# A layer of Mamba, attention and routed experts: attention, experts and last norms put into one block, with routing in two parts

**Trace summary.** One profiled execution on the slowest core, in us unless ns is written; L12 is line 12 of the kernel. 1 busy time (PEld: TensorE's weight loads), 2 busy tenths in 40 slices (PEclk: granted clock), 3 DMA queues, 4 the chain that ended last, 5 costly groups with the idle time before them and its releaser, 6 DMA issues. The chain is left out here.

```text
span 1041.2 us, 18849 instructions
## 1 busy us (share of the span) xinstructions
PE 749.1 (72%) x5297; PEld 505.1 (49%) x5298; DVE 649.8 (62%) x1639; ACT 504.0 (48%) x987; POOL 393.9 (38%) x500
## 2 busy tenths in 40 slices
PE   5788887887482669989898988888710999997000
PEld 3565666555352334535353544443310999997000
DVE  3888888896265747858586869772150454554585
ACT  3566555542171036545455555565400666675144
POOL 1233332233210012353535354644543355554254
PEclk8989988888595569989899999996855899999555
DMA  1000000000185312342424242312011222220241
GB/s 43 16 21 26 26 6 25 26 16 11 58 280 159 116 49 65 94 110 71 113 75 117 71 115 82 87 49 68 21 41 53 73 84 81 73 83 29 83 121 41
DMA packets 87082, 72.34 MB, mean 69 GB/s; under 512 B 10931, under 2 KB 78138, under 8 KB 87006
## 3 DMA queue, kind: packets, MB, share of 16 engines
q1 hardware_dynamic: 81726, 60.29, 20.7%
q0 software_dynamic: 5280, 11.13, 3.3%
HBM read 44.05 MB, written 22.12 MB: 64 GB/s over the span
## 5 line engine op out<-in xcount | busy, mean ns | idle before, releaser
L1350 ACT ACTIVATE pb<-psB 128x512 f32<-128x512 f32 (+1 forms) x352 | 186.2, 558 | 187.5 <-PE psB L1629 182.7
L1414 DVE TENSOR_REDUCE mx<-psB 128x1 f32<-128x384 f32 (+3 forms) x352 | 208.2, 633 | 92.8 <-PE psB L1611 92.5
L1609 PE MATMUL psB<-kx,qx 72*128 72x384 bf16 (+3 forms) x512 | 145.7, 336 | 19.2 <-DMA kx<-k_parts 19.1
L1629 PE MATMUL psB<-qx,kx 75*128 75x256 bf16 (+3 forms) x512 | 132.4, 320 | 29.5 <-DMA qx<-mparts 24.2
L1310 POOL TENSOR_SCALAR_AFFINE_SELECT pb<-pb 128x512 f32<-128x512 f32 x128 | 81.1, 639 | 162.7 <-ACT pb L1350 162.0
L1644 PE MATMUL psB<-pb,vx 128*32 128x512 f32 (+3 forms) x1024 | 104.3, 481 | 13.7 <-POOL pb L1310 13.7
L1611 PE MATMUL psB<-hide,ident 128*128 128x128 bf16 x512 | 109.7, 239 | 0.0
L1880 POOL DMA_INDIRECT results<-y_e,dest x72 | 70.0, 972 | 78.8 <-DVE y_e L1947 71.9
L1629 PEld LDWEIGHTS psB<-qx,kx 75*128 75x128 bf16 x512 | 44.9, 102 | 110.0 <-ACT pb L1350 52.7
L1940 DVE TENSOR_TENSOR pre<-psE,biases 128x512 f32<-128x512 f32 x72 | 49.8, 691 | 56.2 <-PE psE L1978 49.9
L1986 PE MATMUL psE<-w2s,gT 128*128 x576 | 80.0, 282 | 4.3 <-ACT gT L1909 4.3
(11 more groups left out here) (246 smaller groups left out, 1334.1 us busy)
## 6 DMA issues: line engine op xcount, KB each, us to landing
qx<-q_parts SPq DMA_DIRECT2D x96, 96.0 KB
kx<-k_parts SPq DMA_DIRECT2D x96, 96.0 KB
hin<-slots SPq DMA_DIRECT2D x72, 64.5 KB
ys<-results SPq DMA_DIRECT2D x16, 256.0 KB, 3.1
q_parts<-qpart SPq DMA_DIRECT2D x8, 384.0 KB
k_parts<-kpart SPq DMA_DIRECT2D x8, 384.0 KB
xin<-in_L_attn_X SPq DMA_DIRECT2D x8, 256.0 KB
x_rows<-x1o SPq DMA_DIRECT2D x8, 256.0 KB
```

The costliest lines, as they stand in the source:

```text
L1350: nc.scalar.activation(pb[step % PBUF][:, h0:h0 + heads, 0:width], src, ACT.Exp).then_inc(exp_ready, 2 if u == NEXP - 1 else 1)
L1414: nc.vector.tensor_reduce(mx[:, h0:h0 + heads, qt], ps[:, S_BANK + u % banks, 0:heads * width].rearrange("p (h n) -> p h n", n=width), AX. ...
L1609: nc.tensor.matmul(out, qx[q][0:QK_ROWS, h0 + j, qt * P:(qt + 1) * P], kx[q][0:QK_ROWS, h0 + j, 0:width], start=True, stop=False)
L1629: ins = nc.tensor.matmul(ps[:, E_BANK + u % E_BANKS, j * width:(j + 1) * width], kx[q][0:MAX_ROWS, 4 * g + h0 + j, kt * P:(kt + 1) * P], q ...
```

**Timings so far.**

| what | value |
|---|---|
| runs | 1035.17, 1040.55, 1047.82 us; median 1040.55 us |
| profiled execution | 1042.99 us; span in the profile 1041.2 us |
| granted TensorE clock, mean | 0.83 of full speed |
| busy share: PE, DVE, ACT, POOL | 72%, 62%, 48%, 38% |
| Mamba and the projection of q, k, v | 0 to 322 us |
| attention: row 0's maxima; eight rows; tail of row 7 and plan | 322 to 374; 374 to 748; 748 to 800 us |
| experts; last norms | 800 to 968; 968 to 1041 us |

**Computes.**

```python
x1 = mamba(X) + X                              # then a norm without gain; (8, 512, 128), f32
q, k, v = split(x1 @ w_qkv)                    # 16 heads of 8 features
att = softmax(causal(q @ k.T / sqrt(8))) @ v @ w_o
h = layernorm(x1 + att) * g1 + b1
gates, experts = top2(softmax(h @ wg))         # 2 of 8 experts for each token, gates sum to 1
for each token and each of its two experts e:
    y += gate * (gelu(h @ w1[e] + bb1[e]) @ w2[e] + bb2[e])      # 128 -> 512 -> 128
out = layernorm(x1 + layernorm(h + y) * g2 + b2)
```

**Change tried.**

- **One block.** Attention, experts and last norms become `attention_and_experts`: two barriers go, the expert loop is unrolled, and buffers of the later parts lie over dead ones of the earlier.
- **First loads on two queues.** SP issues row 0's twelve loads of q; ACT's queue issues row 0's twelve of k, then all 24 of row 1, which stood on SP's queue ahead of row 0's maxima.
- **Slots.** Copies, heads, divisions, `split max` and the like get slots of their own (`PLACES`); PV_LAG is 5; three of a row's scatters move into the second row after it, and the scatters wait for the whole choice. In row 7 the mask is added by PE (one more 128-column matmul for each of 64 diagonal heads) and POOL masks nothing.
- **Routing in parts.** Rows 0 to 5 and rows 6 and 7 are planned apart, with 55 + 23 = 78 tiles in place of 72. The first plan runs in row 7's slots. Fills are SP's direct DMAs at a place read from the table. A slot's payload carries the destination and the gate.
- **Weights.** w2 is loaded in rows 1 and 2, biases in row 3, w1 in row 7 after the fills.
- **Beats.** In beat n PE does up(n+2), down(n), turn(n+4); ACT turned(n+3), gelu(n+1), and the gate times result(n-1), in place of the w1 copy; DVE bias(n+2) and result(n); POOL the store of n-2; POOL and DVE copy w1 in turn; SP loads tile n+8. The offsets are read from the table by the engines, a beat ahead on DVE and POOL. Beats -5 to -1 stand in row 7's last slots.
- **Row 7's tail** stands in beats 0 to 36 (`TAIL`).
- **Norms** of rows 0 to 5 start at beats 61, 64, 68, 71, 75, 78, those of rows 6 and 7 at 82 and 83, fifteen steps each. The sums are two plain additions, as the gate is applied before. x1 + b2 is now computed by POOL in `mamba_layer` (`shift`) and stored in DRAM.

```diff
-PV_LAG = 4
+PV_LAG = 5
+PLACES = [("copy last pv", 0, 5), ("last heads", GROUPS - 1, 6), ("last divide", GROUPS - 1, 7), ("out", 0, 8), ("copy out", 0, 9),
...
+          ("max rows", 0, 38), ("copy pv", 2, 38), ("split max", 0, 39), ("heads", 2, 41), ("divide", 2, 42)]
+CHAIN_AT = [23 + i // 2 for i in range(14)] + [33, 33, 34, 34, 35, 35, 36]
+SCATTER_AT = [37, 38, 40, 41, 43, 44, 46, 47]
+PLAN_AT = [6 + i // 2 for i in range(PLAN)]
+EARLY_BEATS = {39: -5, 40: -4, 41: -3, 42: -2, 43: -1}
+TAIL = {"copy last pv": 1, "last heads": 1, "last divide": 2, "out": 2, "copy out": 3, "wo": 3, "residual": 4, "rstd": 4, "normalise": 5,
+        "gain": 5, "turn h": 8, "copy h": 9, "logits": 10, "gate": 16, "ranks": 16}
+TAIL_CHAIN = [11 + i // 3 for i in range(14)] + [17 + i // 3 for i in range(CHAIN - 14)]
+TAIL_SCATTER = [20 + i for i in range(TOPK * TILES)]
+TAIL_PLAN = [20 + i // 3 for i in range(PLAN)]
+TAIL_FILL = [29 + e for e in range(E)]
+NORM_AT = [FIRST_TILE[1] + 6 + 7 * b // 2 for b in range(SPLIT)] + [JOBS + 4 + i for i in range(BATCH - SPLIT)]
...
         @block.sync
             for g in range(GROUPS):
-                load_group(sp, 0, 0, g)
+                for s in range(PARTS):
+                    load_q(sp, 0, 0, g, s)
...
-            for g in range(GROUPS):
-                load_group(sp, 0, 1, g)
             load_v(sp, 0, 1)
             store_max(sp, 0, 0)
...
+            sp.wait_ge(e_ps, (BATCH - 1) * NEXP)
+            for e in range(E):
+                fill(0, e)
+            sp.wait_ge(s_ps, (BATCH - 1) * NMAX)
+            for e in range(E):
+                sp.dma_start(w1s[:, e * F:(e + 1) * F], w1[e]).then_inc(w1_loaded, 16)
+            ahead = 8
+            for j in range(ahead):
+                load_tile(j)
...
         @block.gpsimd
+                    elif what == "beat":
+                        if n % 2 == 0 and 0 <= n + 4 < JOBS:
+                            copy_w1(pool, nc.gpsimd, n + 4, at_w1[n + 4])
...
+                        if 0 <= n - 2 < JOBS:
+                            store_result(n - 2)
...
         @block.scalar
+            for g in range(GROUPS):
+                for s in range(PARTS):
+                    load_k(act, 0, 0, g, s)
+            for g in range(GROUPS):
+                load_group(act, 0, 1, g)
...
+                        if 0 <= n + 3 < JOBS:
+                            turned(n + 3)
+                        if 0 <= n + 1 < JOBS:
+                            gelu(n + 1)
+                        if 0 <= n - 1 < JOBS:
+                            gate_result(n - 1)
...
         @block.vector
+                        if 0 <= n + 2 < JOBS:
+                            bias(n + 2)
+                        if 0 <= n < JOBS:
+                            result(n)
+                        if n % 2 == 1 and 0 <= n + 4 < JOBS:
+                            copy_w1(dve, nc.vector, n + 4, at_w1[n + 4])
+                        if n % 2 == 0 and 0 <= n + 5 < JOBS:
+                            at_w1[n + 5] = find_w1(dve, n + 5)
+                        if 0 <= n + 3 < JOBS:
+                            find_bias(n + 3)
```

More of the change, by code:

```diff
@@ L323, in body @@
                 xw_step(row, 2)
+                if not first:
+                    shift(it * 2 + p - 1)
                 if not last:
@@ L329, in _ @@
             norm(Row(BATCH // 2 - 1, 1))
+            shift(BATCH - 1)
         @block.scalar
@@ L1135, in attention_layer, with wait, offset, part @@
         x1_rows = x1_dram.rearrange("b (t p) d -> b p t d", p=P)
+        x1b_rows = x1b_dram.rearrange("b (t p) d -> b p t d", p=P)
         v_rows = v_dram.rearrange("b (t p) d -> b p t d", p=P)
+        def wait(eng, sem, value):
+            if value > 0:
+                eng.wait_ge(sem, value)
+        def offset(eng, row, j, bound):
+            return eng.value_load(table[0:1, row, j:j + 1], min_val=0, max_val=bound)
+        def part(b):
+            return 0 if b < SPLIT else 1
         def times(it, p):
@@ new lines, in _ @@
+            ahead = 8
+            for j in range(ahead):
+                load_tile(j)
+            for row, (what, n) in [(b, item) for b in (BATCH - 1, BATCH) for item in SCHEDULES[b]]:
+                if what == "beat" and 0 <= n < JOBS - ahead:
+                    load_tile(n + ahead)
+                elif what == "gain" and row == BATCH:
+                    copy_h(sp, end, 1)
+                elif what == "fill" and row == BATCH:
+                    fill(1, n)
+                elif what == "load norm":
+                    load_norm(n)
+                elif what == "store":
+                    sp.wait_ge(o_ready, n + 1)
+                    sp.dma_start(out.rearrange("b (t p) d -> b p t d", p=P)[n],
+                                 o[n % NORM_RING][:, :, :]).then_inc(out_stored[n % NORM_RING], 16)
@@ L1316, in body @@
                         spread_v(pool, it, p + 1)
-                    elif what == "last norm" and not first:
+                    elif what == "rstd" and not first:
                         norm(it, p - 1)
-                    elif what == "last gain" and not first:
+                    elif what == "gain" and not first:
                         gain(it, p - 1)
@@ new lines, in second_norm @@
+            def second_norm(b, half):
+                q = b % NORM_RING
+                act.wait_ge(shift_ready[1], b + 1)
+                wait(act, out_stored[q], 16 * (b // NORM_RING))
+                for t in range(2 * half, 2 * half + 2):
+                    ins = nc.scalar.activation(o[q][:, t, :], rl[q][:, t, :], ACT.Identity, bias=shift[1][q][:, t:t + 1],
+                                               scale=lrs[1][q][:, t:t + 1])
+                if half:
+                    ins.then_inc(o_ready, 1)
@@ L1386, in body @@
                         oT_copy(before, GROUPS - 1)
-                    elif what == "last out" and not first:
+                    elif what == "copy out" and not first:
                         oT2_copy(before)
-                    elif what == "turn h" and not first:
+                    elif what == "copy h" and not first:
                         hT_copy(it, p - 1)
@@ new lines, in down @@
+            def down(j):
+                if j == 0:
+                    pe.wait_ge(moe_loaded, E * 16)
+                at = at_w2[j]
+                pe.wait_ge(g_ready, j + 1)
+                wait(pe, y_ready, since(j, y_bank))
+                for c in range(FC):
+                    ins = nc.tensor.matmul(ps[:, y_bank(j), 0:D], gT[j % 2][:, c, :], w2s[:, bass.ds(at + c * D, D)],
+                                           start=(c == 0), stop=(c == FC - 1))
+                ins.then_inc(y_ps, 1)
@@ new lines, in body @@
+            def body(it, p, first, last, items):
+                row, before, after = Row(it, p), Row(it, p - 1), Row(it, p + 1)
+                for what, n in items:
+                    if what == "beat":
+                        if 0 <= n + 2 < JOBS:
+                            up(n + 2)
+                        if 0 <= n < JOBS:
+                            down(n)
+                        if 0 <= n + 1 < JOBS:
+                            find_w2(n + 1)
+                        if 0 <= n + 4 < JOBS:
+                            turn(n + 4)
+                    elif what == "exp":
@@ L1727, in body @@
                         heads(before, n)
-                    elif what == "last out" and not first:
+                    elif what == "out" and not first:
                         out_proj(before)
-                    elif what == "last norm" and not first:
+                    elif what == "wo" and not first:
                         out_proj2(before)
                     elif what == "turn h" and not first:
-                        pe.wait_ge(otok_ready, row(2 * GROUPS, 2))
+                        if it * 2 + p < BATCH:
+                            pe.wait_ge(otok_ready, row(2 * GROUPS, 2))
                         turn_h(it, p - 1)
```

1045 lines of the change are left out of this document (484 added, 561 removed).

**After the run.** Faster: a run takes 7.9% less time than it did.

The kernel became faster: 960.5 us by the median of four runs (954.63 to 965.99), 1043.28 before in the same comparison; the ratio is 0.921, with a 95% interval of 0.912 to 0.931. The forecast was 940, its range 912 to 988. The profiled run took 956.43 us, 86.6 less than that of before, where the sum of the forecast had 102.5.

What follows compares the result with a forecast made beforehand. PE bounds attention's rows and the middle of the experts, chains of dependent steps and barriers the stretches between and behind; -76 - 12.5 - 14 - 2 + 2 = -102.5 from 1042.99 gives 940 us, range 912 to 988.

Steps and rivals of the forecast that it cites:

- Part 1: From row 7's last product to the end (tail, experts, last norms): 217 us for 293, so -76 us.
- Part 2: Start of attention: row 0's maxima stores no longer wait behind row 1's loads, first exponent product earlier, -12.5 us.
- Part 3: Attention rows 0 to 6: new slots remove a third of PE's idle time, 2 us per row, -14 us.
- Part 4: Row 7: masking matmuls +4, early beats +3, PE idle time -9 as POOL's masking goes, in sum -2 us.
- Part 5: Mamba: one more addition per row on POOL and a store, only the eighth unhidden, +2 us.
- (a): Rival: POOL and DVE stretch each other and bind the beats from the start, 2.4 us each, 980 us; chance 0.17.
- (b): Rival: attention doesn't move, as first loads are bound by transfer and waits only shift, 967 us; chance 0.10.
- (c): Rival: the last norms aren't hidden, six rows run behind the beats, 955 us; chance 0.06.
- (d): Rival: the granted clock keeps TensorE at its lower level through all 80 beats, slower at 1067 us; chance 0.05.

Runs made afterwards that it cites:

- e4: Against the changed kernel, all copies of w1 on DVE and none on POOL; 963.4 us in one execution.
- e10: Against the changed kernel, SP loads w1 at the start of row 7, ahead of row 6's copies of h and the fills; 962.1 us in one execution.
- e2: Against the changed kernel, row 0's loads in pairs and row 1's behind them, all on SP's one queue; 969.5 us in one execution.
- e3: Against the changed kernel, the experts' bias loads moved from row 3's end to row 7, behind row 6's residual input; 959.4 us in one execution.
- c3: Changed kernel with biases in row 7, w1 before fills, w1's copies and last gain on DVE, plan in slots 0 to 8; 941.1 us median, ratio 0.905.
- e8: Against the changed kernel, the gain of the last norms on DVE and no longer on POOL; 952.4 us in one execution.
- e7: Against the changed kernel, norms of all eight rows start after the last tile, none in the beats; 979.4 us in one execution.
- e11: Against the changed kernel, POOL masks row 7's diagonal units again and PE's 64 extra matmuls go; 974.9 us in one execution.

**Why the prediction was right, and where it was not.**

**Part 1 held in its sum and not in its split.** Forecast 217 us for what follows row 7's last product, measured 222.7. Beats 0 to 60: 129 forecast, 134.6 measured. The plain beat of 1.90 was right (50.00 of 50 us busy); the stalls of the tail were 12 us over 116 + 7 and not 6: I had counted POOL's total load and not that w1's copies stand in its order behind gains and scatters. Of the runs e4 and e10 give part of it back. The forecast's next cut is the last store: beats 61 to 79 with 59 us, measured 50.6, of which PE's matmuls, which end in beat 77, take 38.3. I had spread six rows' work over these beats, but a row's fifteen steps take fifteen beats: rows 3 to 5, which start at beats 71, 75 and 78, end behind the last tile by the schedule itself. With that work gone DVE and POOL were busy for 40 of the 50.6 us each, 2.7 us per beat and not 3.1. Behind the last store 29 were forecast and 37.5 measured. To ACT's last norm it is 29.0, but that holds steps of rows 3 to 5 which I had put into the beats, so that the term's size was luck. The rest, 8.5, is a term that I didn't have: the last output's way, and over 6 us from 948 to 954.7 in which the profile shows nothing; the merged block's end has it, the old last block had about 1. The errors, +5.6, -8.4 and +8.5, nearly cancel. What fills these 6 us is open.

**Part 2 was mis-sized**, -12.5 for -5.3. Two terms failed: that row 0's stores of the maxima land 2.3 us after issue, and that two queues bring the first product forward by 0.5. From the maxima to the first exponent product it took 7.3 us and not 4 (16.4 before), and the first product came 3.5 later. The 2.3 is a median of other rows' stores, and the earlier trace rows had shown that row 0's differ: their last issue ended at 360.93 + 5.64 = 366.57, and PE went on at 374.27, 7.7 us later. I had named the bound ("if the transfers themselves are late and not the issues") and rated it too low; e2 shows that the two queues are still worth 5.5. The Trainium skill's page "DMA: Bandwidth & Descriptors", section "Issuing engines are not separate DMA queues", says that DMAs started by several engines interleave on the same 16 DMA engines and that this saves only the time to initiate them. The runs agree: what was gained is the place of the stores in SP's order, and the transfers themselves came no sooner, the first group even later (12.2 for 9.3 us).

**Part 3** was nearly right in size, -10.7 for -14, and only in part by its mechanism. PE's 13.7 us of waits for POOL's masks are gone (the page of after has 0.2 at that line), but a row at full clock got shorter by 0.8 us and not by 2: most of those waits hadn't been in the way. Rows 1 to 6 gained 12.5 us. Six times 0.8 is 4.8 of it; the rest, 7.7, goes with the clock, which was 0.94 in the mean before and 0.98 after, where I had written "I count on no change there". That part was luck, as far as is known: why the clock fell less often isn't shown, and the shorter idle times of PE are only one candidate. From the first exponent product to row 1's stores it took 1.8 longer (36.7, then 38.5). Some 5.4 us were given back in row 4 by something I had put down as harmless: I had placed w2's loads "behind all that the next row needs", and had not looked at the biases, which stand ahead of the next residual's input. e3 shows it.

**Part 4 had the wrong sign**, -2 for +4.3. The step that failed is the 9 us of PE's idle time that were to go: it was 9.7 us before (50.68 - 40.96) and 10.5 after (55.03 - 44.58). New waits stand in it, PE's turn of h behind the division first of all, so "the plan hides on DVE" failed too; but c3, without that wait and w1's, still has C at 54.3 (14 us of it at clock 0.50, 10 in the changed kernel), so these two account for little of the row. The added work was there: busy time rose by 3.6 us though the clock was higher, 0.91 for 0.80. The clock is then no reason for the longer row; it helped. What masks and early beats cost at equal clock, and what would bring the idle time down, is open.

**Part 5** can be read apart from Mamba's scatter: from Mamba's last normalisation to the next block's first instruction the change added about 1.4 us (4.7 before, 6.1 after), for +2. That Mamba ended 5.8 us earlier lies within the scatter of its end, 6 us over the thirteen profiles; an effect of the change isn't shown.

The rivals: (a), with beats of 2.4, fell by the quiet beats at 1.90 and e4. Its factor, 0.65 of stretching, was a misreading of a mean. The source view of the same line in the kernel before:

```profile
L2175 DVE SCALAR_TENSOR_TENSOR s_l<-ys,gates,s_l x32: 337/340/1382, 973.6 to 1025.5; 128x128 f32<-128x128 f32 x32
```

Seven of the 32 took 1351 to 1382 ns, each of them beside a product of POOL's (1.26 to 1.32 us) that had started 0.03 to 0.12 us earlier, and each ended some 0.15 us behind it; the other 25 took 337 to 352. So these sums weren't slowed by a share: they lasted as long as POOL's product did. As to the Trainium skill's rule in "Perfetto Trace Analysis", section "Optimizing Scalar/DVE Operations", that DVE and GpSimd share a read port: the trace agrees where POOL multiplies or copies beside DVE's two-input sums (1351 to 1382 ns for 340, 1056 and 1555 for 686), and e4 and e8 show that moving work from POOL to DVE helps here all the same. (b) holds for more than half of part 2. (c) is e7, at +14.6 us; the forecast's 15 for it was about right. (d) was far off: the clock was 1.00 in nearly all beats, all but 7 of 173 us.

**What to carry to other kernels.**

When stages are merged, check each engine's and queue's order and not only its load: the stalls found here (biases ahead of a residual's input, w1 copies behind scatters, a division behind a plan) are needed items behind unneeded ones, on an engine or queue that is half idle. But not each was worth its length: the first two gave 5.4 and 3.7 us, the third nothing that could be measured, and with 13.7 us of waits for masks gone a row at full clock was 0.8 us shorter. Work moved into a stage's beats may not be hidden there but end behind it, so sum the beats and what follows them together. A mean of durations can hide two kinds: look at the least and the longest before making a factor of it. And a short stall of PE can cost more than its length, through the clock behind it: in row 4 a wait of 3.56 us was followed by 7 us at clock 0.51, and without it (e3) the row was 5.7 us shorter.

**What the runs showed that was not expected.**

- Issuing row 0's loads faster on two queues made the first group land later: 12.2 to 13.7 us behind the first load in twelve profiles, 9.3 on one queue (e2) and 9.0 before.
- Work taken from PE didn't shorten a row: with 64 extra matmuls row 7 took 54 to 60 us in twelve profiles, without them 64.2 in the only one, at a granted clock of 0.50 to 0.53 for 25 us in which PE was 84 to 100% busy.
- The clock can stay low while PE is fully busy: in e10 row 1 took 52.5 us and not 44.5, with PE busy for 5.00 of 5 us at clock 0.50 from 410 to 420, as its windows say:

```profile
410.00:415.00 5.00, 5.00 (x29) 1.69 (x21) 1.60 (x4) 1.68 (x3) 0.63 (x1) 0.50 0.55 145
...
415.00:420.00 5.00, 5.00 (x28) 2.77 (x27) 2.79 (x6) 2.20 (x5) 0.64 (x1) 0.50 0.01 3
```

Around the fall, from 403 to 410, PE was busy for 5.24 of 7 us at a mean clock of 0.78. What kept the clock down so long behind it is open: e7's row 1 took 52.6 us in the same way, and e11's row 2 50.1, where the changed kernel's row 2, with a short fall at the same place, took 46.0.
